# Up products over six PSUM banks, and GpSimd's weight residues in four pieces, in the last layer of a four-layer kernel

## What was changed

Ups no longer alternate between banks 0 and 1. A table made ahead (`place_ups`) gives each up one of six banks: the first seven by a list, the others the bank that was used longest ago, except around the rounds whose gates lie in banks 2 to 5, where only banks 0 and 1 are taken. Each up waits for the silu of the up that had its bank before, and for the weighing of the units whose gates lay there. The places of the transposes, of the first gates, of the shared expert and of the first high parts in the lead are moved. Each low part of the weights that GpSimd makes from round 5 on is made by four operations of 128 columns in place of one of 512.

```diff
--- before.py
+++ after.py
@@ -48,8 +48,9 @@
 LEAD1, CATCH_UP = 7, (*range(2, 10), 33, 34)
 SUMS_AT = 64
 NSPREAD = 3
-ODD_AT, COMB_AT, GATES_AT, SHARED_AT, HIGH_AT, GATES_NEXT_AT = 6, 7, 8, 10, 9, 12
-SCALAR_FROM, HIGH_UPS_LATER = 5, 4
+ODD_AT, COMB_AT, GATES_AT, SHARED_AT, HIGH_AT, GATES_NEXT_AT = 8, 8, 10, 12, 10, 13
+LEAD_BANKS = (0, 1, 5, 2, 3, 0, 1)
+SCALAR_FROM, HIGH_UPS_LATER, LOW_PIECES = 5, 4, 4
 GATE_SETS = ((0, 3), (3, 6), (6, 8))
 SIGMOID_ORDER = (1, 2, 0)
 SIG_LOW, SIG_HIGH = -88.72, 17.33
@@ -394,11 +395,38 @@
             before = 2 * LEAD1 + sum(3 if i in CATCH_UP else 4 for i in range(k))
             return min(before, 2 * UNITS1)
 
+        def gate_steps(k):
+
+            return any(k in (2 * r - 1, 2 * r, 2 * r + 1) for r in range(KT, ROUNDS1, KT))
+
+        def place_ups():
+
+            last_up, table = [-1] * 6, []
+            k = -1
+            for h in range(2 * UNITS1):
+                while h >= ups_before(k + 1):
+                    k += 1
+                if h < len(LEAD_BANKS):
+                    at = LEAD_BANKS[h]
+                else:
+                    at = min((0, 1) if k < 1 or gate_steps(k) else range(6), key=lambda b: last_up[b])
+                r = (k - 2) // (2 * KT) * KT
+                gated = at > 1 and k >= 1 and (last_up[at] < ups_before(2 * r - 1) if r > 0 else last_up[at] < 2 * LEAD1)
+                table.append((at, last_up[at], PER1 * (max(r, 0) + 1) if gated else 0))
+                last_up[at] = h
+            return table
+
+        def last_on_gate_banks(h):
+
+            return max(n for n in range(h) if up_place[n][0] > 1)
+
         def pairs_of(w):
 
             r, i = divmod(w, PER1)
             half, first = divmod(i, 2)
             return r, half, 2 * first
+
+        up_place = place_ups()
 
         def load_shifted(eng, b):
 
@@ -557,11 +585,17 @@
             def low_weights1(r):
 
                 pool.wait_ge(l1_up_hi, r - SCALAR_FROM + 1)
-                pool.tensor_tensor(up_lo[r % NUP], raw[r % 2][:, 0:HALF], up_hi[r % NUP].bitcast(F32), ALU.subtract)\
-                    .then_inc(l1_up_split, 2)
+                for q in range(LOW_PIECES):
+                    c = slice(q * HALF // LOW_PIECES, (q + 1) * HALF // LOW_PIECES)
+                    last = pool.tensor_tensor(up_lo[r % NUP][:, c], raw[r % 2][:, c], up_hi[r % NUP][:, c].bitcast(F32),
+                                              ALU.subtract)
+                last.then_inc(l1_up_split, 2)
                 pool.wait_ge(l1_down_hi, r - SCALAR_FROM + 1)
-                pool.tensor_tensor(down_lo[r % NDOWN], raw[r % 2][:, HALF:2 * HALF], down_hi[r % NDOWN].bitcast(F32),
-                                   ALU.subtract).then_inc(l1_down_split, 2)
+                for q in range(LOW_PIECES):
+                    c = slice(q * HALF // LOW_PIECES, (q + 1) * HALF // LOW_PIECES)
+                    last = pool.tensor_tensor(down_lo[r % NDOWN][:, c], raw[r % 2][:, HALF:2 * HALF][:, c],
+                                              down_hi[r % NDOWN][:, c].bitcast(F32), ALU.subtract)
+                last.then_inc(l1_down_split, 2)
 
             def keys_low():
 
@@ -842,7 +876,7 @@
                 act.wait_ge(l1_up, 2 * w + i + 1)
                 if w >= NSILU:
                     act.wait_ge(l1_hw, w + 1 - NSILU)
-                act.activation(silus[w % NSILU][:, i * HALF:(i + 1) * HALF], bank[i], ACT.Silu).then_inc(l1_silu, 1)
+                act.activation(silus[w % NSILU][:, i * HALF:(i + 1) * HALF], bank[up_place[h][0]], ACT.Silu).then_inc(l1_silu, 1)
 
             def high1(w):
                 act.wait_ge(l1_hw, w + 1)
@@ -875,9 +909,8 @@
                 if h < len(GATE_SETS):
                     prob_middle(h)
                 if h == COMB_AT - 1:
+                    shared_silus()
                     copy_combT()
-                if h == COMB_AT:
-                    shared_silus()
                 if h == HIGH_AT:
                     high1(0)
                     high1(1)
@@ -1581,6 +1614,7 @@
             def turn_comb1():
                 pe.wait_ge(keys_ready, len(GATE_SETS))
                 pe.wait_ge(prob_ready, len(GATE_SETS))
+                pe.wait_ge(l1_silu, 5)
                 for n, (t0, t1) in enumerate(GATE_SETS):
                     pe.wait_ge(parts1_ready, n + 1)
                     for t in range(t0, t1):
@@ -1590,6 +1624,7 @@
 
             def turn_odd():
                 pe.wait_ge(odd_ready, 1)
+                pe.wait_ge(l1_silu, 3)
                 for t in range(NT):
                     last = nc.tensor.transpose(bank[4 + t // 4][0:KE, (t % 4) * P:(t % 4 + 1) * P], odd_gates[:, t, :], ident)
                     if t % 4 == 3:
@@ -1609,10 +1644,16 @@
                 r, half, pair = pairs_of(w)
                 if w % PER1 == 0 and i == 0:
                     pe.wait_ge(l1_up_split, 2 * (r + 1))
-                if w >= 1:
-                    pe.wait_ge(l1_silu, 2 * (w - 1) + i + 1)
+                at, prior, weighed_units = up_place[h]
+                if prior >= 0:
+                    pe.wait_ge(l1_silu, prior + 1)
+                elif at in (2, 3):
+                    pe.wait_ge(prob_ready, len(GATE_SETS))
+                    pe.wait_ge(keys_ready, at - 1)
+                if weighed_units:
+                    pe.wait_ge(l1_hw, weighed_units)
                 c = slice((pair + i) * P, (pair + i + 1) * P)
-                three(bank[i], (up_hi[r % NUP][:, c], up_lo[r % NUP][:, c]), cols(half), True, True).then_inc(l1_up, 1)
+                three(bank[at], (up_hi[r % NUP][:, c], up_lo[r % NUP][:, c]), cols(half), True, True).then_inc(l1_up, 1)
 
             def gates1(w):
                 r, half, _ = pairs_of(w)
@@ -1623,6 +1664,8 @@
                     pe.wait_ge(combT1_act, 1)
                 else:
                     pe.wait_ge(l1_hw, w if half == 1 else w - PER1 * (KT - 1))
+                    if w >= PER1 and half == 0:
+                        pe.wait_ge(l1_silu, last_on_gate_banks(ups_before(w // 2)) + 1)
                 c = slice(half * HALF, (half + 1) * HALF)
                 for g in range(ROW_GROUPS):
                     k = slice(g * CELL, g * CELL + 3 * EC)
```

## What the kernel has to compute

```python
x = x + L0_xattn(ctx_1024, layernorm(x), ...)     # a short convolution
x = x + L0_ffn(layernorm(x), ...)                 # 8 experts, top 2
x = x + L1_xattn(layernorm(x), ctx_1024, ...)     # 16 heads
x = x + L1_ffn(layernorm(x), ...)                 # below

def L1_ffn(hidden_states, router_w, expert_bias, w_gate, w_down, w_gate_shared, w_down_shared):
    NUM_EXPERTS, TOP_K, ROUTED_SCALE, HIDDEN, INTER = 160, 8, 2.5, 128, 64
    x = hidden_states.reshape(-1, HIDDEN)                        # 1,024 tokens
    probs = sigmoid(x @ router_w.T + expert_bias)
    top_w, top_idx = top_k(probs, TOP_K)
    top_w = top_w / (sum(top_w) + 1e-09) * ROUTED_SCALE
    combine = zeros((T, NUM_EXPERTS)).at[arange(T)[:, None], top_idx].set(top_w)
    h1 = silu(einsum('th,eih->eti', x, w_gate))
    h1w = h1 * combine.T[:, :, None]
    routed = einsum('eti,ehi->th', h1w, w_down)
    shared = silu(x @ w_gate_shared.T) @ w_down_shared.T
    return routed + shared
```

## Where the time went without the edit

| | |
|---|---|
| median of 3 runs | 418.17 us (417.67 to 420.25) |
| the profiled execution: own time, span | 420.99 us, 419.2 us |
| PE (TensorE matmul) busy | 387.3 us, 92% of the span |
| PEld (TensorE weight load) busy | 282.8 us, 67% |
| DVE (VectorE) busy | 351.3 us, 84% |
| ACT (ScalarE) busy | 271.7 us, 65% |
| POOL (GpSimd) busy | 135.5 us, 32% |
| chain that ended last | PE 58%, DVE 16%, issue 11%, ACT 8%, DMA 4% |

### Its profile

One profiled execution on the slowest core, in us unless ns is written; L12 is line 12 of the kernel. 1 busy time (PEld: TensorE's weight loads), 2 busy tenths in 40 slices (PEclk: granted clock), 3 DMA queues, 4 the chain that ended last, 5 costly groups with the idle time before them and its releaser, 6 DMA issues.

```text
span 419.2 us, 5422 instructions
## 1 busy us (share of the span) xinstructions
PE 387.3 (92%) x1740; PEld 282.8 (67%) x1740; DVE 351.3 (84%) x482; ACT 271.7 (65%) x418; POOL 135.5 (32%) x126
## 2 busy tenths in 40 slices
PE   0789999999899899799998989999999999999996
PEld 0667776766564346577876768778877788768784
DVE  2888878887895547876899999989999899999996
ACT  1652545653457762877866777788878787686772
POOL 3144466532021694450231133324322143320000
PEclk9999999999999999899999999999999999999999
DMA  6401111113021033039996698568896779992831
GB/s 190 148 2 38 38 41 38 42 52 101 0 50 27 8 98 99 0 98 216 219 214 155 145 223 191 144 163 188 205 199 150 174 175 204 200 200 45 194 68 51
DMA packets 26300, 50.20 MB, mean 120 GB/s; under 512 B 2447, under 2 KB 6567, under 8 KB 26271
## 3 DMA queue, kind: packets, MB, share of 16 engines
q1 hardware_dynamic: 24759, 47.99, 49.7%
q10 hardware_dynamic: 1512, 1.86, 1.5%
HBM read 48.04 MB, written 1.02 MB: 117 GB/s over the span
## 4 chain that ended last, share of the span: by engine, by line
PE 58%; DVE 16%; issue 11%; ACT 8%; DMA 4%; ACTq 1%; POOL 1%; DVEq 0%; SPq 0%; POOLq 0%
PE psum L1278 16%; PE psum L1280 14%; PE psum L1279 14%; DVE hw L1234 4%; DMA gate<-gate_dram 3%; ACT stacks L851 2%; PE psum L1481 2%; ACT par_hi L851 2%; PE psum L1448 2%; PE psum L1521 1%; DVE xn L924 1%; DVE values_room L1234 1%; DVE stacks L1012 1%; DVE stats L912 1%; PE psum L1382 1%
## 5 line engine op out<-in xcount | busy, mean ns | idle before, releaser
L1278 PE MATMUL psum<-xT_hi,w_hi 128*128 128x512 f32 x224 | 93.3, 416 | 6.1 <-ACT silu_out L845 2.7
L1280 PE MATMUL psum<-xT_hi,w_lo 128*128 128x512 f32 x224 | 89.4, 399 | 0.0
L1279 PE MATMUL psum<-xT_lo,w_hi 128*128 128x512 f32 x224 | 89.0, 397 | 0.0
L1238 DVE TENSOR_TENSOR stacks<-hw,stacks 128x1024 fp32r<-128x1024 f32 x40 | 58.4, 1461 | 6.9 <-ACT stacks L851 6.6
L560 POOL TENSOR_TENSOR w_lo<-raw,w_hi 128x512 fp32r<-128x512 f32 x15 | 25.1, 1671 | 111.6 <-ACT w_hi L860 111.6
L1278 PEld LDWEIGHTS psum<-xT_hi,w_hi 128*128 128x128 f32 x224 | 42.2, 189 | 28.0 <-issue 6.3
L851 ACT ACTIVATE stacks<-hw 128x1024 fp32r<-128x1024 f32 x40 | 42.4, 1060 | 22.5 <-DVE hw L1234 22.5
L1280 PEld LDWEIGHTS psum<-xT_hi,w_lo 128*128 128x128 f32 x224 | 42.4, 189 | 10.0
L1279 PEld LDWEIGHTS psum<-xT_lo,w_hi 128*128 128x128 f32 x224 | 42.6, 190 | 7.5
L1278 PE MATMUL psum<-stacks,h_all 128*128 128x512 f32 x96 | 38.1, 396 | 0.3 <-DVE stacks L1238 0.3
L1280 PE MATMUL psum<-stacks,h_all 128*128 128x512 f32 x96 | 37.8, 394 | 0.0
(11 more groups left out here) (269 smaller groups left out, 833.0 us busy)
## 6 DMA issues: line engine op xcount, KB each, us to landing
raw<-w_in SPq DMA_DIRECT2D x20, 512.0 KB, 4.3
turned<-gate_dram SPq DMA_DIRECT2D x20, 512.0 KB, 8.1
more_room<-gate_dram SPq DMA_DIRECT2D x20, 512.0 KB, 9.1
gate<-gate_dram SPq DMA_DIRECT2D x20, 512.0 KB, 10.8
raw<-w_in SPq DMA_DIRECT2D x8, 384.0 KB, 3.1
par<-split_in ACTq DMA_DIRECT2D x1, 528.0 KB, 8.9
resid<-x SPq DMA_DIRECT2D x1, 512.0 KB, 4.0
gate_dram<-gate_rows SPq DMA_DIRECT2D x1, 480.0 KB, 3.3
```

Of the source, the lines that this page charges most:

```text
L1238: dve.tensor_tensor(h1_lo[w % NH1], weighed[w % NHW], h1_hi[w % NH1].bitcast(F32), ALU.subtract)\
L1278: mm(dst, wh, rh, start=start, stop=False)
L1279: mm(dst, wh, rl, start=False, stop=False)
L1280: return mm(dst, wl, rh, start=False, stop=stop)
```

## Forecast, written ahead of the run

TensorE and VectorE were taken as both nearly full in the last layer's loop, leaving only TensorE's idle time to remove: 418.2 - 2.7 - 1.5 + 1.0 = 415.0 us, plus half a us for VectorE, 415.5 us, range 411 to 421.

## Timing with the edit

Change in run time: +1.4%.

The changed kernel takes 424.45 us (median of 4 runs, 423.9 to 425.67); the kernel before, beside it, 417.92 us (417.47 to 420.25). The ratio is 1.0143, 95% interval 1.0102 to 1.0185: slower by 1.4%. The profiled execution took 425.67 us with a span of 423.9 us.

What follows compares the result with a forecast made beforehand.

Steps and rivals of the forecast that it cites:

- the four GpSimd pieces I take as neutral: GpSimd's low parts in four pieces: shorter but more frequent holds of VectorE, less a fixed cost each; no term in the sum.
- pieces fit its gaps better: On VectorE beside GpSimd: four pieces hold it for shorter times but four times as often, and fit its gaps better.
- the strongest way to slower: Each of eight pieces waits for a VectorE operation; GpSimd needs 11.2 of 11.0 us, raw weights late, ScalarE stands; 424 us.
- the two largest waits of ups for silus in the loop: Last layer's loop, two banks: ups wait for silus that ScalarE gives late; removing 1.6 + 1.1 us saves 2.7 us.
- short stalls and a better filled lead: Short stalls hidden by modelled matmul ends, and a better filled lead, may add 1 to 2 us gain; 1.5 in the sum.
- new waits: Ups wait for weighed gates and gates for silus, some tenths of a us at each of four gate rounds; about 1 us.
- half a us for VectorE: Allowance for VectorE as the bound, taking the forecast from 415.0 to 415.5 us.
- the prediction's own reservation: A down still waits for VectorE, so six banks give little where VectorE is the bound.

## Looking back

### Why the prediction was wrong

The prediction forecast 415.5 us (411 to 421) from 418.2 us; the kernel took 424.45 us, 1.4% slower.

**The main cause.** Four operations of 128 columns made GpSimd's work of a round last longer, from 1.3 to 2.3 us for each low part to up to 5.65 us, because each piece waits for a whole VectorE operation. SyncE loads the next raw weights only when that work is done, and the gates of a later unit stand behind this load in SyncE's order; they were issued late, VectorE waited 14.2 us for them in all (0.9 us before), and ScalarE and TensorE behind it. With one operation in place of four and the six banks kept, the kernel took 415.93 us, 0.9954 of the time before (0.9927 to 0.9981), with no such wait. With the pieces kept and a third buffer for the raw weights, so that SyncE waits for work of one round earlier, it took 411.41 us (0.9835, 0.9778 to 0.9892). With the pieces alone on two banks it took 427.82 us (1.0212, 1.0148 to 1.0276).

**The step that failed: "the four GpSimd pieces I take as neutral".** The term was put at 0 and cost about 8 us on six banks (1.0143 less 0.9954 is 0.0189 of 418 us). By the profiled executions that is the sum of two effects: a gain of 2.6 us in the first rounds that GpSimd's low parts serve, up to round 9, and a loss of 10.4 us behind it, once gates came late. The reasoning on VectorE, that pieces fit its gaps better, was near the truth: its busy time fell, 342.2 against 351.3 us. What it left out was who waits for GpSimd's last operation. The profile before held this: SyncE's longest wait in the loop was for GpSimd, and a load of `gate` took 10.8 us (median) to land, so a gate issued some us late has little to absorb it. In the waits of the kernel before, from 175 to 425 us:

```profile
SPq L453 <- POOL h_all L563: 88.0, 11, 10.5
...
DVE hw L1234 <- DMA gate<-gate_dram: 0.9, 1, 0.9
```

SyncE is no compute engine, and its idle time costs nothing as such; but what stands behind the wait in its order was needed, and one late gate shows already.

**The side that was named as the strongest way to slower was right in its first half.** It had each piece wait for one VectorE operation, at about 1.4 us a piece, GpSimd fall behind, and 424 us, at a chance of 0.18. The 1.4 us was right: beside a busy VectorE a piece took 1.41 us. But it let ScalarE stand for the late raw weights. ScalarE waited for none of them from 175 to 425 us; it was the gates queued behind the raw load that came late, and VectorE that stood. With the pieces and a third buffer GpSimd worked 35.68 of 40 us from 280 to 320 and kept up, so that it is busy most of the round was not the trouble; the wait in front of the gates was. That its 424 us met the measured 424.45 us so closely is in part luck.

The Trainium skill, "SBUF — State Buffer", section "Who interferes with whom", says that a VectorE instruction with two SBUF inputs contends with a GpSimd instruction that reads SBUF, that what they contend for is an exclusive lock, and that a VectorE instruction with at most one SBUF input, outside its two-port modes, does not contend. The trace agrees: with the pieces and the third buffer, VectorE's product of silus with gates from SBUF took 1416 ns (a mean of four, three of which met a piece) and the same product with gates from PSUM, beside the pieces too, 1210 ns. The Trainium skill, "DMA: Bandwidth & Descriptors", section "Anatomy of one DMA — SWDGE (gpsimd) path", says of DMA engines in general that they do not wait on semaphores, and that such a wait happens on the issuing sequencer before dispatch. The trace fits it: SyncE issued the raw load at 256.43 us, when GpSimd's last piece was done, and the gates behind it only then, at 256.80 us.

**The six banks.** The prediction put them at -2.7 us for the two largest waits of ups for silus in the loop, -1.5 for short stalls and a better filled lead, +1.0 for new waits and half a us for VectorE, -2.7 in all. With one operation and six banks the kernel was faster by 0.46% (0.19 to 0.73), about 1.9 us: the sign was right and the size near, but most of it came from another place, so the nearness is in part luck. Counted from a point ahead of the last layer where all kernels have the same instructions, each of the four profiled kernels with six banks was 2.6 us ahead when the loop's first mark (ScalarE's high part for round 5) came, and the one with two banks and pieces 0.0. This is the lead, ahead of 180 us, and the waits that the prediction added up begin at 180 us. In the kernel before, the third up stands there:

```profile
174.24 0.50 PE L1278 MATMUL psum<-xT_hi,w_hi 128*128 128x512 f32 x1 [2.11 <-ACT silu_out L845]
```

It is the kind of wait that the prediction meant, an up that waits for the silu of its bank, and with six banks the longest one there is 1.3 us. In the loop, from 180 us on, waits for silus fell from 3.8 to 0.5 us as forecast, but TensorE's waits in all only from 5.1 to 4.0 us, since those for VectorE's low parts grew from 0.8 to 3.0. There the prediction's own reservation held, that six banks give little where VectorE is the bound: from round 5 to the end they gave about 1 us. The profiled executions put the six banks at 3.6 us in all; medians of all runs show less, and why is not known.

**What stays open.** Why the pieces, once nothing waits for them, make the kernel 4.4 us faster than one operation (411.41 against 415.79 us, both with six banks and a third buffer) was read from VectorE's shorter stalls and TensorE's shorter wait for its low parts (0.7 against 3.0 us), but not tested apart.

### What to carry to other kernels

Profiled executions of two kernels are best lined up at a point ahead of the change: here they lay up to 2.2 us apart before it acted. And before an operation is cut in pieces, look at who waits for the last piece, and what stands behind that waiter in its own queue: here 3 to 7 us more in most rounds, on an engine that was busy a third of the time, delayed a load that nobody needed yet, and with it gates that were needed at once. A DMA queue that waits for a buffer to come free holds everything behind it, so a load with slack wants one buffer more, as was shown here, or perhaps a place behind the urgent one, which no run tried. With one buffer more the same pieces were a gain (411.41 against 415.79 us), so a change that loses should be asked which of its waits lost before it is dropped.

### What the runs showed of the hardware that was not expected

A late gate cost TensorE more than its wait. After the wait of 2.25 us that ended at 320.07 us in the changed kernel, the granted clock stood at half for a while; the windows around it (busy PE, PEld, DVE, ACT and POOL, then TensorE's granted clock, DMA share and GB/s):

```profile
318.00:320.00 2.00, 0.00 (x0) 0.00 (x0) 2.00 (x3) 1.52 (x3) 0.00 (x0) 0.96 0.67 238
320.00:322.00 2.00, 1.93 (x5) 1.55 (x6) 1.79 (x2) 1.69 (x4) 0.00 (x0) 0.50 0.85 239
322.00:324.00 2.00, 2.00 (x10) 0.90 (x9) 0.64 (x2) 1.39 (x3) 1.05 (x3) 0.68 1.04 225
324.00:326.00 2.00, 2.00 (x10) 1.64 (x9) 1.95 (x3) 1.59 (x3) 2.00 (x6) 1.00 0.46 85
```

TensorE started nothing from 318 to 320 us, the granted clock fell to 0.50, the level of 1.2 GHz, and matmuls of 512 columns went out 0.43 us apart for 3 us, where they go out 0.23 us apart at 1.00. By 324 us the clock was back. The same happened after the wait that ended at 371 us. By the granted clock of these windows, each of the two stretches cost about 1.7 us of full speed, an estimate. The kernel before has such a stretch in the lead: after the wait of 2.11 us that ended at 174.24 us, the granted clock was 0.84, 0.50 and 0.81 in the windows of 2 us from 174 to 180, by the same estimate again about 1.7 us; with six banks it stayed at 1.00 there, so part of the 2.6 us that six banks gave in the lead is this clock. With the third buffer and the pieces the profiled execution had a mean granted clock of 1.00 and no such stretch in the loop.
